# The bias of g is added by VectorE as it takes the row of biases out of PSUM, in place of a TensorE product and a ScalarE copy

## The edit

The row of the means stays a product of two steps on TensorE and ends there (`stop` on its last step). The third product, of the identity with the bias, is left out. ScalarE no longer copies the row; VectorE adds the bias, which lies in `bgB_s` in all partitions, as it reads the row out of PSUM, right after its result of stage SYM. Each step of the product now raises `bias_row_mm`, and VectorE waits for both.

```diff
             def image_out(b, stage):
-                if stage == SYM:
-                    act.wait_ge(bias_row_mm, b + 1)
-                    nc.scalar.copy(gb_s[:], psum[:, 1, C:C + P]).then_inc(bias_row_out, 1)
-                elif stage == TEE:
+                if stage == TEE:
...
                     for k in range(KT):
                         nc.tensor.matmul(psum[:, 1, C:C + P], s1[:, b % 2, k, C:C + 1].to_broadcast([P, P]), wgtT_s[:, k, 0:DV],
-                                         start=(k == 0), stop=False)
-                    nc.tensor.matmul(psum[:, 1, C:C + P], ident[:], bgB_s[:], start=False, stop=True).then_inc(bias_row_mm, 1)
+                                         start=(k == 0), stop=(k == KT - 1)).then_inc(bias_row_mm, 1)
...
                 if stage == SYM:
-                    ins = tt(e_s[:], psum[:, 0].rearrange("p (k n) -> p k n", k=KT), s1[:, b % 2, :, 0:C], ALU.add)
+                    tt(e_s[:], psum[:, 0].rearrange("p (k n) -> p k n", k=KT), s1[:, b % 2, :, 0:C], ALU.add).then_inc(mid_ev, 1)
+                    if b == 0:
+                        dve.wait_ge(consts, 16 * len(early_consts))
+                    dve.wait_ge(bias_row_mm, KT * (b + 1))
+                    tt(gb_s[:], psum[:, 1, C:C + P], bgB_s[:], ALU.add).then_inc(bias_row_out, 1)
+                    return
```

## The computation

```python
def layer0(x):
    xf = x.reshape(b, c, n)                                  # n = 4096
    theta_x = einsum('ic,bcn->bni', theta_w, xf) + theta_b
    phi_x = einsum('ic,bcn->bin', phi_w, xf) + phi_b[None, :, None]
    g_x = einsum('ic,bcn->bni', g_w, xf) + g_b
    f = einsum('bni,bim->bnm', theta_x, phi_x) / n
    y = einsum('bnm,bmi->bni', f, g_x)
    wy = conv1x1(y, w_w) + w_b
    return batch_norm(wy) * gamma + beta + x                 # statistics over all four images

def layer1(x):
    theta, phi, g = conv1x1(x), maxpool2(conv1x1(x)), maxpool2(conv1x1(x))
    attention = softmax(theta^T phi)
    return gamma * conv1x1(g attention^T) + x
```

## The kernel as it stood

| | before |
|---|---|
| time, median of 3 | 193.07 us (193.03 to 193.61) |
| profiled execution, its own time | 193.71 us |
| its span, slowest core (all cores) | 191.9 us (189.8 to 191.9) |
| TensorE matmul, busy | 175.4 us, 91% |
| VectorE, busy | 133.0 us, 69% |
| ScalarE, busy | 108.5 us, 57% |
| chain that ended last: TensorE, ScalarE, VectorE, DMA | 74%, 8%, 8%, 5% |
| line 650, the product of the bias with the identity | 8 matmul records, 1.5 us of records |
| line 407, ScalarE's copy of the row | 4 copies, 1.1 us |

### Its profile

How to read it: one execution, slowest core, us unless ns; L and a number is a source line. 1 busy time by engine, 2 the same in 40 slices (tenths; PEclk the granted TensorE clock), 3 DMA queues, 4 the chain that set the end, 5 groups by cost and what they waited for, 6 DMA issues and landing times.

```text
span 191.9 us, 2970 instructions; the slowest of 8 cores (189.8 to 191.9 us)
## 1 busy us (share of the span) xinstructions
PE 175.4 (91%) x1108; PEld 152.4 (79%) x1108; DVE 133.0 (69%) x222; ACT 108.5 (57%) x196; POOL 29.3 (15%) x58
## 2 busy tenths in 40 slices
PE   0769999999999989999999999987798999899992
PEld 0769999999999989998977657665366777688991
DVE  1166567557867698598527797988797899565553
ACT  5144654256566664592353676567977976845210
POOL 1000100000000000000020156000262443443400
PEclk9999999999999999999999999999759999999999
DMA  6899999999999993000000143000000001512323
GB/s 144 242 320 323 333 336 324 324 286 321 312 294 349 307 299 134 0 3 0 0 0 3 27 111 135 0 0 5 2 2 0 0 0 58 163 56 64 122 90 111
DMA packets 11230, 26.87 MB, mean 140 GB/s; under 512 B 1232, under 2 KB 2896, under 8 KB 11216
## 3 DMA queue, kind: packets, MB, share of 16 engines
q1 hardware_dynamic: 11216, 26.68, 44.2%
HBM read 24.32 MB, written 2.10 MB: 138 GB/s over the span
## 4 chain that ended last, share of the span: by engine, by line
PE 74%; ACT 8%; DVE 8%; DMA 5%; issue 3%; SPq 0%; DVEq 0%; ACTq 0%
PE psum L626 10%; PE psum L606 9%; PE psum L607 9%; PE psum L608 9%; PE psum L627 7%; PE psum L628 7%; PE psum L629 4%; DMA in_ring<-in_xT 4%; PE psum L833 4%; ACT psum L527 3%; PE psum L865 3%; PE psum L657 2%; PE psum L662 2%; DVE xT L1052 2%; ACT expT L546 1%
## 5 line engine op out<-in xcount | busy, mean ns | idle before, releaser
L626 PE MATMUL psum<-xT 128*128 128x258 f32 x128 | 45.5, 355 | 8.1 <-DVE xT L1049 5.0
L1052 DVE TENSOR_TENSOR xT<-in_ring,xT 128x1024 fp32r<-128x1024 f32 x31 | 37.5, 1223 | 17.4 <-ACT xT L447 17.3
L447 ACT CAST xT<-in_ring 128x1024 fp32r<-128x1024 f32 x31 | 32.2, 1052 | 11.4 <-DMA in_ring<-in_xT 11.4
L627 PE MATMUL psum<-xT 128*128 128x258 f32 x128 | 37.8, 295 | 0.0
L628 PE MATMUL psum<-xT 128*128 128x258 f32 x128 | 37.7, 295 | 0.0
L626 PEld LDWEIGHTS psum<-xT 128*128 128x128 f32 x128 | 25.9, 202 | 8.7 <-issue 5.0
L629 PE MATMUL psum<-xT 128*128 128x130 f32 x128 | 29.7, 232 | 0.0
L387 POOL TENSOR_SCALAR pT<-expT 128x1024 fp32r<-128x1024 f32 x16 | 20.1, 1256 | 43.4 <-ACT expT L546 43.4
L627 PEld LDWEIGHTS psum<-xT 128*128 128x128 f32 x128 | 26.1, 204 | 0.1
L629 PEld LDWEIGHTS psum<-xT 128*128 128x128 f32 x128 | 25.8, 201 | 0.0
L628 PEld LDWEIGHTS psum<-xT 128*128 128x128 f32 x128 | 25.8, 201 | 0.0
(11 more groups left out here) (187 smaller groups left out, 319.5 us busy)
## 6 DMA issues: line engine op xcount, KB each, us to landing
in_ring<-in_xT SPq DMA_DIRECT2D x31, 512.0 KB, 10.2
xl<-in_x SPq DMA_DIRECT2D x8, 512.0 KB, 10.5
xadd<-in_x SPq DMA_DIRECT2D x4, 512.0 KB, 4.2
out_y<-ostage SPq DMA_DIRECT2D x6, 256.0 KB, 2.4
in_ring<-in_xT SPq DMA_DIRECT2D x2, 256.0 KB, 2.8
out_y<-ostage SPq DMA_DIRECT2D x4, 128.0 KB, 1.9
wgtT<-in_wgtT SPq DMA_DIRECT2D x1, 256.0 KB, 9.8
theta<-theta SPq DMA_DIRECT2D x4, 64.0 KB, 2.0
```

The lines of the kernel that those rows point to most:

```text
L447: nc.scalar.copy(xT_hi(n), xt_in[:, n % XRING]).then_inc(tr_hi, 1)
L626: nc.tensor.matmul(gram_bank(b, GRAM_C)[:, 0:SYMW], own[:, 0:P], own[:, 0:SYMW], start=first, stop=last)
L627: nc.tensor.matmul(gram_bank(b, GRAM_A)[:, 0:SYMW], low[:, 0:P], own[:, 0:SYMW], start=first, stop=False)
L1052: tt(xT_lo(n), xt_in[:, n % XRING], xT_hi(n), ALU.subtract).then_inc(tr_lo, 1)
```

## Expected

The prediction took TensorE as the bound where the change acts; removing four bias products of 0.22 us, with VectorE's additions hidden, gave 193.07 - 0.88 = 192.2 us, range 191.8 to 192.9 us.

## Measured

The kernel needs nearly the same time, 0.31% less.

The changed kernel took 193.00 us (median of 20 runs) against 193.58 us (20 runs) for the kernel before: ratio 0.9969, 95% interval 0.9957 to 0.9980. That is 0.60 us less, with 0.39 to 0.83 us by the interval.

A forecast was written before the change was run, and what follows sets the result against it.

The forecast's parts named there:

- the prediction's sum: In the image stages, TensorE's bias product leaves the chain of waits: four times 0.22 us, 0.88 us in all.
- VectorE's addition is hidden: After VectorE's result of SYM: one addition per image, about 0.28 us, row out by about 92.5 us, TEE only at 93.3 us.
- The way to the slow side: Image 2's stretch: VectorE's four additions delay chunks or TEE by 0.28 us each, saving eaten, 194.2 us; slower by over 0.3%: 0.05.
- what the first two images save passes through the one place where the chain of waits leaves TensorE: At 64.08 us ScalarE waits for a TensorE product, so the savings of images 0 and 1 should pass through.
- the sum is 193.07 - 0.88 = 192.2 us: Whole kernel: base 193.07 us less 0.88 us of bias products, the addition hidden, gives 192.2 us.

## Looking back

### Why the prediction was right in its mechanism and off in its size

**The main cause of the measured outcome is the TensorE product that is gone.** TensorE is busy almost without a break through the image stages, and the product of the bias with the identity took 0.22 us of it for each of four images. From the first transpose of image 0 to the batch norm's first product the kernel took 68.96 to 69.03 us on every core before and 68.12 to 68.14 us after: 0.82 to 0.91 us less, about 0.88, as the prediction's sum has it. With the product alone left out and ScalarE's copy kept, the same stretch took 68.12 to 68.14 us and the kernel 0.74 us less (0.29 to 1.18).

**VectorE's addition is hidden: right.** It takes 0.28 us an image, and for the last image the row is out 0.92 us ahead of the stage that needs its bank. With VectorE taking the row in ScalarE's place and the product kept, the kernel took 0.9990 (0.9971 to 1.0009) of its time, and the stretch stayed at 68.98 to 69.03 us. The way to the slow side, four additions on the path and 194.2 us, did not come about.

**That what the first two images save passes through the one place where the chain of waits leaves TensorE, another copy on ScalarE at 64 us: right.** Between the first transposes of images 1 and 2 the changed kernel takes 21.05 to 21.07 us in place of 21.27 to 21.30, and between those of images 2 and 3 18.17 to 18.19 in place of 18.38 to 18.41: the same 0.22 us, though the first of the two holds that place.

**The step that failed is the last one, "the sum is 193.07 - 0.88 = 192.2 us".** Both of its terms were off: the time came out 0.80 us above the forecast, some 0.5 us of it by the base and 0.28 us by the gain. With either one right the sum would have stayed within the range.

- The base. 193.07 us was the median of three runs; over 20 runs, which spread from 193.01 to 194.80 us, the kernel before takes 193.58 us. Two of the three lay at the low end of that spread. With the full 0.88 us off the better base, 192.7 us would have come out.
- The gain. The time fell by 0.60 us (0.39 to 0.83), not by 0.88. The sum took it that all that follows the stages moves ahead as a whole on the slowest core. The work does; a stretch at half clock need not. Behind the last weight product (the last with which TensorE makes the second layer's weights, 8.4 us after the stages) the granted clock of TensorE falls from 2.4 to 1.2 GHz for 6.83 us. On 47 cores of six kernels that are alike from there on, the time from that product to the end was 83.05 us where the fall came early (27.2 us behind the product) and 84.44 us where it came late (30.2 us), 0.38 us for each us. When 24 idle products, whose results nothing uses, were added where TensorE waits, no core had the fall, and the same time was 84.36 to 84.57 us on all 16 cores of two kernels. The two together say that the fall's place sets most of the spread of this rest, with the reserve that the added products also change the work there.

**Where the missing 0.28 us of the gain went stays open.** It is missing on the slowest core alone. Averaged over the eight cores nothing is missing: their mean span is 189.89 us after (20 runs) against 190.80 and 190.67 us before (two later batches of 23 and 19 runs), 0.77 to 0.91 us less.

- For the fall of the clock: had it stood still while the work came 0.88 us earlier, 0.38 us for each us would be 0.33 us given back, and 0.55 us left, near the measured 0.60.
- Against it: on the slowest cores of the two profiles the fall did move, from 136.80 to 136.53 us, and came 0.43 us later against the work. By the same relation that is 0.17 of the 0.37 us by which the rest grew; the other 0.2 us is what single cores scatter by (0.14 us about the line, for each of the two). With the bias product made three times the stages took 1.82 us more and the kernel 2.01 us more (1.37 to 2.67); with the row made in one step they took 1.79 us less and the kernel 1.41 us less (0.89 to 1.94). Both intervals hold the plain sum too.
- The rival that no run rules out is which core is the slowest. The first transposes of the eight cores lie between 28.28 and 31.12 us in these two profiles, and the slowest core is the one with the latest, 30.99 us before and 31.12 us after. With the idle products in both kernels, and no fall, the mean span of the cores fell by 0.91 us and the time by about 1.2 us (0.75 to 1.7): there too the slowest core is off the mean by as much as what is missing here, the other way.

### What to carry to other kernels

Where an engine is busy without a break, a product of 0.22 us that another engine can do in its slack is worth what its piece of the chain says, for each time that it stands there. Take the base from as many runs as the gain needs: here the median of three runs was off by 0.5 us, as much as the gain. Where the time is that of the slowest of eight cores, read the mean of their spans beside it: here the mean fell by the whole of what was removed (0.77 to 0.91 us) and the time by 0.60 us. And look behind the changed stretch for something that need not move with the work, such as a fall of the granted clock; here it can account for a part of the difference, which isn't shown.

### What the runs showed of the hardware

Within a few microseconds, the stretch at half clock does not follow the program. On 47 cores of six kernels it began 27.2 to 30.5 us behind the last weight product, and so at another place of the same work on each core, over a range of 3.3 us. On 24 of 48 profiled cores the full clock ahead of it had lasted 119.46 or 119.47 us, in five kernels whose image stages differ by up to 1.8 us, and had begun anywhere from 13.6 to 17.4 us after the start of these cores; on the others it lasted longer, up to 129.70 us. The Trainium skill says of the clock gate's window, on the page "TensorE: Matmul & The Clock Gate", section "Part 1: The HAM clock gate", that it is free-running and does not reset when the kernel starts; the trace agrees, with the range of 3.3 us and with that one duration behind starts 3.7 us apart.

Adding 24 idle products of 128x512 to a stretch in which TensorE waits took the fall away and cost 0.66 us (0.33 to 0.99) net in the kernel before. In this kernel and the changed one the time from the last weight product to the end became 84.36 to 84.57 us, at the upper end of the 83.05 to 84.44 us that it was with the fall, and above it.
